# Sorted expert layers in blocks of 512 slots in place of 256, with one set of first-layer accumulators

**Profile.** How to read it: one execution, slowest core, us unless ns; L and a number is a source line. 1 busy time by engine, 2 the same in 40 slices (tenths; PEclk the granted TensorE clock), 3 DMA queues, 4 the chain that set the end, 5 groups by cost and what they waited for, 6 DMA issues and landing times. The chain is left out here.

```text
span 2097.7 us, 30790 instructions
## 1 busy us (share of the span) xinstructions
PE 1213.1 (58%) x8548; PEld 831.8 (40%) x8548; DVE 1202.6 (57%) x2570; ACT 731.1 (35%) x1204; POOL 593.7 (28%) x529
## 2 busy tenths in 40 slices
PE   1338840338738738748643895034344788888753
PEld 1217840126426426426441784024233333333343
DVE  4737653278477477567564675336465555555545
ACT  1416730220220120120110773012244788888411
POOL 1326647217216315415401664720100000000010
PEclk9999975669869879879855998568676999999977
DMA  5002231100000000000010233200000000000001
GB/s 145 31 13 75 77 54 52 46 1 1 0 0 0 0 0 0 0 0 0 0 40 11 72 77 57 53 18 0 11 0 0 1 0 0 0 0 0 1 6 40
DMA packets 52562, 46.32 MB, mean 22 GB/s; under 512 B 10500, under 2 KB 45368, under 8 KB 52472
## 3 DMA queue, kind: packets, MB, share of 16 engines
q1 hardware_dynamic: 43384, 26.55, 4.4%
q0 software_dynamic: 9088, 18.63, 4.0%
HBM read 28.64 MB, written 16.52 MB: 22 GB/s over the span
## 5 line engine op out<-in xcount | busy, mean ns | idle before, releaser
L1869 ACT ACTIVATE attn_probs<-attn_psb 128x1024 f32<-128x1024 f32 x288 | 274.0, 1028 | 64.2 <-PE attn_psb L1881 63.7
L619 POOL DMA_INDIRECT ffn_yg<-y_rows,ffn_index x156 | 169.4, 1086 | 228.6 <-PE ffn_ps_t L634 102.7
L1117 PE MATMUL ssm_ps<-ssm_X,ssm_SM 128*128 128x256 f32 x768 | 190.2, 408 | 9.0 <-DVE ssm_Y L1262 9.0
L1818 DVE TENSOR_TENSOR attn_probs<-attn_probs,attn_tri 128x128 f32<-128x128 f32 x512 | 123.5, 288 | 97.5 <-ACT attn_probs L1869 97.0
L1117 PEld LDWEIGHTS ssm_ps<-ssm_X,ssm_SM 128*128 128x128 f32 x768 | 155.1, 206 | 36.0 <-issue 11.2
L1881 PE MATMUL attn_psb<-attn_qs,attn_ks 128*128 128x512 f16 (+3 forms) x768 | 150.9, 330 | 28.7 <-ACT attn_probs L1869 20.7
L697 ACT ACTIVATE ffn_hT<-ffn_ps_h,experts_b1T,experts_scales 128x256 f32<-128x256 f32 x312 | 150.8, 563 | 19.6 <-PE ffn_ps_h L649 16.0
L1896 PE MATMUL attn_psb<-attn_probs,attn_vs 128*32 128x512 f32 (+3 forms) x1536 | 140.4, 491 | 10.3 <-DVE attn_probs L1818 10.2
L755 POOL DMA_INDIRECT ffn_og<-o_rows,ffn_place x128 | 120.8, 944 | 81.7 <-PEq L747 43.3
L715 DVE TENSOR_SCALAR ffn_h<-ffn_hT,experts_scales 128x1024 f16<-128x1024 f32 x78 | 58.9, 755 | 141.1 <-ACT ffn_hT L697 141.1
L664 PE MATMUL ffn_ps_o<-experts_w,ffn_h 128*128 x624 | 118.7, 219 | 33.5 <-DVE ffn_h L717 33.5
(11 more groups left out here) (308 smaller groups left out, 2807.2 us busy)
## 6 DMA issues: line engine op xcount, KB each, us to landing
o_rows<-ffn_out_sb SPq DMA_DIRECT2D x78, 128.0 KB
y_rows<-ffn_y SPq DMA_DIRECT2D x8, 512.0 KB, 2.6
ffn_yg<-y_rows,ffn_index POOLq DMA_INDIRECT x156
x_res<-in_L_attn_x SPq DMA_DIRECT2D x4, 512.0 KB, 6.3
prep_raw<-in_L_ffn_W SPq DMA_DIRECT2D x1, 2048.0 KB, 10.5
prep_raw<-in_L_ffn_W SPq DMA_DIRECT2D x8, 256.0 KB, 6.6
ffn_og<-o_rows,ffn_place POOLq DMA_INDIRECT x128, 2.5
out_x<-x_res SPq DMA_DIRECT2D x1, 2048.0 KB, 8.7
```

The lines of the kernel that those rows point to most:

```text
L619: g_.indirect_dma_start(yg[:, i % RING, j].rearrange("p n d -> p (n d)"), None, w.y_rows.ap(), bass.IndirectOffsetOnAxis(ap=index[:, n:n + ...
L1117: t_.matmul(ps_o[:, o * DI:(o + 1) * DI], SM[:, i % 2, k, r, :], xr(i, k, r), start=(k != 1 and r == 0), stop=(k != 0 and r == 1), skip_gr ...
L1818: ins = v.tensor_tensor(p, p, tri[:], ALU.mult)
L1869: s.activation(probs[:, n % PSLOTS, :], ps_s[n % SLOTS], ACT.Exp, scale=SCALE / (UNIT * UNIT)).then_inc(S["e_done"], 1)
```

**Starting point.**

| what | value |
|---|---|
| median of 3 runs | 2115.94 us (2115.82 to 2121.01) |
| profiled execution, its time | 2099.59 us |
| its span | 2097.7 us |
| PE / DVE / ACT / POOL busy | 58% / 57% / 35% / 28% |
| gathers of rows, L619 | 156, mean 1086 ns |
| Gelu, L697, 128x256 | 312, mean 563 ns |
| halves, L715 and L717, 128x1024 | 78 each, mean 755 and 1284 ns |
| first-layer matmuls, L647, 128x256 | 312, mean 277 ns |
| second-layer matmuls, L664 | 624, mean 219 ns |

**Computes.**

```python
def moe_forward(x, Wg, bg, W1, b1, W2, b2):          # D 128, H 512, E 8, K 2
    gates = jax.nn.softmax(x @ Wg + bg, axis=-1)
    _, top_idx = jax.lax.top_k(gates, K)
    mask = jax.nn.one_hot(top_idx, E, dtype=gates.dtype).sum(axis=-2)
    g = gates * mask
    g = g / jnp.maximum(jnp.sum(jnp.abs(g), axis=-1, keepdims=True), EPS)
    h = jnp.einsum('btd,edh->bteh', x, W1) + b1[None, None]
    h = jax.nn.gelu(h, approximate=False)
    eo = jnp.einsum('bteh,ehd->bted', h, W2) + b2[None, None]
    return jnp.einsum('bte,bted->btd', g, eo)
...
x = x + 0.5 * _L0_ffn_ref(_layernorm(x), ...)        # sorted experts
x = x + _L0_attn_ref(_layernorm(x), ...)             # state space layer
x = x + 0.5 * _L0_ffn_ref(_layernorm(x), ...)        # sorted experts again
x = x + 0.5 * _L1_ffn_ref(_layernorm(x), ...)
x = x + _L1_attn_ref(_layernorm(x), ...)
x = x + 0.5 * _L1_ffn_ref(_layernorm(x), ...)
```

**Patch.** The block grows from 256 to 512 slots, and the number of blocks falls from 39 to 23. The first-layer accumulators, which had two sets taken in turn, have one set of the same total size. TensorE now waits, from the second block on, before every one of the four chunks of the hidden layer until ScalarE has read that chunk of the block before. `PER_BANK` becomes 1, so ScalarE is signalled after each chunk rather than after two. `BT`, `NB`, `PER_BANK` and `HB` follow from `BLK`.

```diff
-BLK = 256
+BLK = 512
 BT = BLK // P
 NB = TILES * P * 2 // BLK + 8 - 1
...
-            ps_h = ectx.enter_context(nc.psum_tensor(f"{tag}_ps_h", [P, 2, HC, BLK], F32))
+            ps_h = ectx.enter_context(nc.psum_tensor(f"{tag}_ps_h", [P, HC, BLK], F32))
...
                         for c in range(HC):
                             cols = slice(c * P, (c + 1) * P)
-                            if i >= 2 and c % PER_BANK == 0:
-                                pe.wait_ge(h_ready, (i - 2) * HC + c + PER_BANK)
-                            o = ps_h[:, i % 2, c, :]
+                            if i >= 1:
+                                pe.wait_ge(h_ready, (i - 1) * HC + c + 1)
+                            o = ps_h[:, c, :]
...
-                            s.activation(hT[:, i % 2, c, :], ps_h[:, i % 2, c, :], ACT.Gelu,
+                            s.activation(hT[:, i % 2, c, :], ps_h[:, c, :], ACT.Gelu,
                                          bias=w.b1T[:, bass.ds(e * HC + c, 1)], scale=SC[:, 6:7]).then_inc(h_ready, 1)
```

**After the run.** New time over old: 1.0159, so slower.

The kernel with blocks of 512 takes 2151.45 us (2151.0 to 2152.29) against 2117.36 us of the kernel before on the same chip: a ratio of 1.0159, with a 95% interval of 1.0141 to 1.0177. It is slower by 34 us, where 16 us of gain were forecast.

What follows compares the result with a forecast made beforehand. TensorE was taken as busiest in an even block loop; the gain lay before it: 10 us of register loads saved per layer, 8 after start and tail, 16 in all, giving 2100 us, 8 times in 10 within 2085 to 2119.

Steps and rivals of the forecast that it cites:

- the price of the gathers: In the expert block loop: four gathers at 1.24 us issue in 5.0 us, inside the block's 5.8 us.
- The register loads: Before the first transposes: one load per block at 0.65 us; 23 in place of 39 save 10 us per layer.
- the net of 8 us a layer: Per expert layer: 10 us saved before the loop leave 8 after start and tail, 16 in all.
- the growth of start and tail: Around each expert layer's loop: start and tail grow with the block, perhaps 3 us a layer.
- calling the loop even: Expert block loop: 23 blocks need 133 us where 39 took 136; with start and tail, no gain.
- The block of 5.8 us: TensorE in the loop: a block of 512 doubles matrix work to about 5.8 us; Gelu and halves stay inside.
- The single set: First-layer accumulators in the loop: even with one set, Gelu and the halves should stay inside the 5.8 us.
- Padding: Expert loop's matrix work: 11,776 slots for 9,984 eat nearly all that the vanished TensorE wait returns.
- The way to the other side: Loads not the hole, or single set and fuller GpSimd queue make blocks 6.2 us: about 2124 us; slower 0.14.

**Why the prediction was wrong.**

**The step that failed is the price of the gathers.** The forecast said that four gathers at 1.24 us issue in 5.0 us, inside a block of 5.8. The 1.24 us were read ahead of the loop, while VectorE was idle. In the loop a gather that begins while VectorE makes an f16 half waits for the end of that operation and then takes 0.82 us more; with blocks of 512 those operations last 1.29 and 2.35 us. Gathers take 1.41 us in the mean, and 1.54 in the late part of the first loop, where four need 7.4 us with the 0.30 us behind each. TensorE kept the forecast pace for the first third of the loop, on blocks gathered ahead, and then waited for rows at 7.4 us a block.

**The gathers are the main cause of the measured outcome**, 34 us of loss in place of 16 of gain. With half of them left out, and every matmul, Gelu and half kept, the kernel took 2090.8 us, 61 below the change's 2151.5 and 33 below the kernel before; of the 62 us between their traces 56 lie in the two expert layers. The trace names VectorE's operations as what stretches the gathers in the changed kernel. Cutting these operations in two brought the gathers to 1.08 us and made GpSimd wait again, but the kernel only to 2146.6 us: TensorE's signal to ScalarE and GpSimd then came up to 2 us late in most blocks, and the state space layer, which was not touched, took 9.9 us longer. So the share of the blocking alone in the 34 us was not isolated.

The Trainium skill, "SBUF — State Buffer", section "Who interferes with whom", says that VectorE and GpSimd share a port pair which one of them holds for a whole instruction, and that VectorE's instructions with at most one SBUF input outside the faster modes do not contend. The trace agrees with the first: 62 gathers began under a half, and 55 of them ended 0.80 to 0.82 us after it. It goes with the second as far as it reaches: the two gathers that began under the addition of the bias, which reads PSUM, one SBUF tensor and a scalar for each partition, took 0.94 us. The Trainium skill, "SBUF — State Buffer", section "A bandwidth-pool intuition that's wrong (but worth ruling out)", gives about 115 ns from VectorE's end to the end of such a wait. The 14 gathers that the first half met after they had begun agree, as they ended 0.12 us after it; those that began under a half ended 0.82 us after it, and there the measurement decides.

**The register loads were right, but their gain was lost.** The forecast of 0.65 us a load and 10 us a layer held: the first transposes came 14.9 us after the first gather, in place of 25.2. Yet the second layer began at 33.7 us, where it had begun at 32.7, so the net of 8 us a layer failed. ScalarE's timeline of the changed kernel shows it:

```profile
141.24 1.01 ACT L688 COPY ffn_ygT<-ffn_ps_t 128x1024 f16<-128x1024 f16 x1 [14.89 <-issue]
145.07 1.01 ACT L688 COPY ffn_ygT<-ffn_ps_t 128x1024 f16<-128x1024 f16 x1 [2.83 <-remote]
148.73 0.78 ACT L697 ACTIVATE ffn_hT<-ffn_ps_h,experts_b1T,experts_scales 128x512 f32<-128x512 f32 x1 [2.64 <-remote]
```

The second copy waits for transposes whose last began at 141.74, and Gelu for matmuls that began at 143.22; both came 3 us or more late by the modelled ends of the matmuls, while GpSimd issued 20 gathers nearly without a pause. With half of the gathers both came at once and the second layer began at 26.1 us. What delays the signals stays open. The forecast's sum also took the growth of start and tail off twice, in calling the loop even and in taking 8 of the 10 us; that is 2 us a layer.

**The block of 5.8 us was right where the rows are there**: 5.72 us, to the end of the loop with half of the gathers.

**The single set cost nothing at 256, and at 512 only where signals were late**: cut to one set, the kernel before took 2122.3 us against 2123.4. In the changed kernel TensorE waited for Gelu to free the set 9.4 us in four waits, all at the starts of the two loops, where its signals to ScalarE were late; with half of the gathers there was no such wait.

**Padding costs more than its matrix work.** The empty slots, 3584 in place of 1792 a layer, all gather the same row, and near the end of the loop packets then take 0.58 us in the mean in place of 0.12. With those slots spread over 128 rows the changed kernel took 2137.8 us.

**The way to the other side** was seen but priced too low: it had the single set and a fuller GpSimd queue at 6.2 us a block and 2124 us. The blocks took 6.7 us in the mean, with GpSimd's gathers as the main cause. Its 2124 us does not follow from its terms either: 143 us of loop and 3 of tail against 136 are 10 us more a layer, which the forecast's 10 us of saved loads would cancel, 2116 us, or, without them, bring to 2136.

**What to carry to other kernels.**

Read the price of a gather issued by GpSimd where VectorE works as it will in the loop, not where it rests: longer VectorE operations hold each gather that meets them for longer, even when VectorE's total does not grow. When blocks grow, the engine that prepares rows ahead of the loop needs its own sum per block, with waits, and some blocks in hand hide its shortage from the first third of a loop. Empty slots should not all point at one row.

**What the runs showed of the hardware that was not expected.**

- Gathers of 128 rows took 0.94 us undisturbed and 2.17 us in the mean when they began under an f16 half of 2048 elements. Of the gathers that began under a half with more than 0.12 us of it left, 474 of 511 in eight traces ended 0.80 to 0.83 us after it, with halves of 1024 or 2048 elements.
- A gather already under way was held too, when the first half, which scales Gelu's result, began up to 0.45 us after it: all 113 such gathers of seven traces ended 0.12 us after that half, and none was held that it met at 0.46 us or later. Where the second half, which reads the first as well, began at most 0.07 us before or after a gather, in four traces with halves of 1024 elements, the gather was not held.
- By the modelled ends of its matmuls, TensorE's signals reached ScalarE 1.4 to 2.0 us late in most blocks with the halves cut in two, and 5.4 us late in every second block when six gathers ran in a row; the cause is open.
- Packets took 0.58 us in the mean near the end of a loop where the empty slots gathered one row, and 0.12 us where they gathered 128 rows.
- One kernel, profiled twice, ran its loop at 3.5 and at about 3.65 us a block, and its two last stages in 82 and in 90 us. The state space layer, which no edit touched, lasted 657.9 to 675.0 us in eight traces; the cause is open.
